# Folding the second layer norm around the FFN product, with Ln and Exp for the roots

**Profiler page.** One profiled execution on the slowest core, in us unless ns is written; L12 is line 12 of the kernel. 1 busy time (PEld: TensorE's weight loads), 2 busy tenths in 40 slices (PEclk: granted clock), 3 DMA queues, 4 the chain that ended last, 5 costly groups with the idle time before them and its releaser, 6 DMA issues.

```text
span 1145.2 us, 30133 instructions
## 1 busy us (share of the span) xinstructions
PE 1110.6 (97%) x11994; PEld 828.5 (72%) x11994; DVE 902.3 (79%) x2488; ACT 771.2 (67%) x1100; POOL 635.5 (55%) x347
## 2 busy tenths in 40 slices
PE   7899999999999999999999999999999999999987
PEld 5467677776867777686777768677776877778666
DVE  6677778777787878778787877878788787778896
ACT  5866576666767666776766767676676767667752
POOL 3455664565646456564655646465464656546562
PEclk8999999999999999999999999999999999999999
DMA  5387678787987878889787988979787786968962
GB/s 189 75 147 130 118 130 164 123 160 130 155 138 134 156 131 155 134 151 142 132 161 123 155 138 151 142 128 162 125 152 140 153 138 127 141 132 137 167 124 80
DMA packets 582507, 159.42 MB, mean 139 GB/s; under 512 B 574048, under 2 KB 580320, under 8 KB 582368
## 3 DMA queue, kind: packets, MB, share of 16 engines
q1 hardware_dynamic: 582368, 157.49, 78.1%
HBM read 12.71 MB, written 2.10 MB: 13 GB/s over the span
## 4 chain that ended last, share of the span: by engine, by line
PE 92%; DVE 4%; ACT 2%; issue 1%; DMA 0%; POOL 0%; DVEq 0%; ACTq 0%
PE m_ps L488 14%; PE s_ps L609 10%; PE s_ps L611 10%; PE s_ps L610 10%; PE z_ps L559 7%; PE z_ps L560 7%; PE z_ps L561 7%; PE m_ps L499 7%; PE o_ps L561 3%; PE o_ps L560 3%; PE o_ps L559 3%; PE z_ps L624 1%; PE s_ps L615 1%; PE z_ps L626 1%; PE z_ps L625 1%; PE o_ps L624 1%
## 5 line engine op out<-in xcount | busy, mean ns | idle before, releaser
L454 POOL TENSOR_TENSOR p_lo<-prob,p_hi 128x1280 f16<-128x1280 f32 (+15 forms) x256 | 573.2, 2255 | 459.8 <-ACT p_hi L739 459.8
L750 ACT ACTIVATE prob<-s_ps,exp_bias,c_score 128x1280 f32<-128x1280 f32 (+15 forms) x256 | 322.9, 1261 | 80.2 <-DVE exp_bias L929 80.2
L559 PE MATMUL z_ps<-pt_hi,v_hi 128*128 128x128 f16 x1600 | 281.1, 219 | 1.5 <-DVE acc L938 1.5
L561 PE MATMUL z_ps<-pt_hi,v_lo 128*128 128x128 f16 x1600 | 281.1, 219 | 0.0
L560 PE MATMUL z_ps<-pt_lo,v_hi 128*128 128x128 f16 x1600 | 281.1, 219 | 0.0
L739 ACT CAST p_hi<-prob 128x1280 f16<-128x1280 f32 (+15 forms) x256 | 279.6, 1092 | 1.7
L609 PE MATMUL s_ps<-k_hi,q_hi 128*128 128x512 f16 (+3 forms) x640 | 222.2, 347 | 2.0 <-issue 2.0
L610 PE MATMUL s_ps<-k_lo,q_hi 128*128 128x512 f16 (+3 forms) x640 | 222.1, 347 | 0.0
L611 PE MATMUL s_ps<-k_hi,q_lo 128*128 128x512 f16 (+3 forms) x640 | 219.6, 347 | 0.0
L923 DVE TENSOR_REDUCE neg_max<-s_ps 128x1 f32<-128x640 f32 (+7 forms) x256 | 192.4, 751 | 16.9 <-PE s_ps L615 13.0
L921 DVE TENSOR_REDUCE neg_max_half<-s_ps 128x1 f32<-128x1024 f32 x128 | 156.3, 1221 | 25.3 <-PE s_ps L611 23.4
(11 more groups left out here) (162 smaller groups left out, 2145.4 us busy)
## 6 DMA issues: line engine op xcount, KB each, us to landing
w_raw<-in_weights SPq DMA_DIRECT2D x16, 512.0 KB, 4.3
pt_hi<-p_hi SPq DMA_TRANSPOSE x256, 3.8
pt_lo<-p_lo SPq DMA_TRANSPOSE x256, 3.7
acc<-in_L_attn_x SPq DMA_DIRECT2D x4, 512.0 KB, 6.4
f_raw<-in_L_ffn_factors SPq DMA_DIRECT2D x1, 2048.0 KB, 9.1
out_x<-f_raw SPq DMA_DIRECT2D x16, 128.0 KB, 2.0
bias_row<-in_L_ffn_bias SPq DMA_DIRECT2D x1, 128.0 KB, 9.1
```

Of the source, the lines that this page charges most:

```text
L454: nc.gpsimd.tensor_tensor(out=p_lo[:, p_place(k), columns(k)], in0=prob[:, p_place(k), columns(k)], in1=p_hi[:, p_place(k), columns(k)], o ...
L559: mm(z_bank(k), v_hi[:, hp, b, :], pt_hi[:, pt, b0 + b, :], start=(b == 0), stop=False)
L561: last = mm(z_bank(k), v_lo[:, hp, b, :], pt_hi[:, pt, b0 + b, :], start=False, stop=(b == n - 1))
L750: nc.scalar.activation(prob[:, p_place(k), columns(k)], s_ps[:, :, :].rearrange("p b n -> p (b n)")[:, b0 * BANK:b0 * BANK + w], ACT.Exp, ...
```

**Old kernel.**

| | us |
|---|---|
| median of 3 runs | 1147.34 |
| lowest, highest | 1146.84, 1147.49 |
| profiled execution | 1146.95 |
| its span | 1145.2 |

**Reference program.**

```python
def _layernorm(x, axis=-1, eps=1e-05):
    m = jnp.mean(x, axis=axis, keepdims=True)
    v = jnp.var(x, axis=axis, keepdims=True)
    return (x - m) / jnp.sqrt(v + eps)
...
    mixed = jnp.einsum('btd,rde->bte', x, factors)
    mixed = mixed / math.sqrt(rank) + bias
...
    x = x + _L0_attn_ref(_layernorm(x, axis=-1), L0_attn_W_K, L0_attn_W_Q, L0_attn_W_V, L0_attn_W_O)
    x = x + _L0_ffn_ref(_layernorm(x, axis=-1), L0_ffn_factors, L0_ffn_bias)
```

**Patch.** The FFN is linear, so the normalised tile is no longer formed. The transposes take the accumulated tile itself. The mean is taken out by centring the summed factors once: a new piece in slot 1 of the last head multiplies them by a matrix of ones on PE, and DVE subtracts the scaled column means. The reciprocal root goes as a factor for each row into the result, times 8 ** -0.5. POOL writes tile plus bias into the result buffer instead of adding the bias in place. The reciprocal root is approximated as Exp(-0.5 * Ln(var)) on ACT, where it was a square root on ACT and a reciprocal on DVE, followed as before by one Newton step; for the second norm that step is on POOL, except for the last group, which stays on DVE. Groups are of two tiles, with the last two tiles by themselves. One table set that has both functions is loaded at the start by an instruction written by hand, and the short Exp that called its table back is gone. FFN step i moves from slot 12 + i to slot 8 + i of the last head, so that 15 steps lie in slots where 11 did. Steps from 9 on use the score banks of PSUM.

```diff
@@ -23,6 +23,7 @@
 QKV_DOWN = 2.0 ** -18
 P_SCALE = 2.0 ** 15
 EXPONENT_BITS = 0x7F800000
+LN_EXP_SET = 6
 def preln_attention_ffn(nc, x, weights, factors, bias, out):
...
@@ -38,10 +39,12 @@
     LAG_HI, LAG_PV, LAG_OUT = 1, 6, 7
-    LN2_PART = 4
-    LN2_LAG = LAG_OUT + LN2_PART - 1
-    FFN_LAG = LN2_LAG + 2
+
+    LN2_GROUPS = [(i, i + 2) for i in range(0, QT - 2, 2)] + [(QT - 2, QT - 1), (QT - 1, QT)]
+    FFN_LAG = LAG_OUT + 1
     FFN_IN_SLOTS = QT + LAG_OUT - FFN_LAG
+
+    FFN_IN_M = QT + 1 - FFN_LAG
     ORDER = [t for i in (6, 7, 0, 1, 2, 3, 5, 4) for t in (QT - 1 - i, i)]
...
@@ -67,7 +70,9 @@
         own = [p for p in own if p[1] < H]
         SLOT_PIECES[k] = range(len(PIECES), len(PIECES) + len(own))
         PIECES += own
-    assert len(set(PIECES)) == len(PIECES) == H * (len(HEAD_PIECES) + 2)
+    SLOT_PIECES[(H - 1) * QT + 1] = [len(PIECES)]
+    PIECES.append(("centre", H - 1, 0))
+    assert len(set(PIECES)) == len(PIECES) == H * (len(HEAD_PIECES) + 2) + 1
     def amax_slot(h):
         return {2: 9}.get(h, (h - 2) * QT + 2)
...
@@ -151,9 +156,13 @@
         i = k - (TILES - QT) - FFN_LAG
         return i if 0 <= i < FFN_IN_SLOTS else None
-    def ln2_position(k):
-        i = k - (TILES - QT) - LN2_LAG
-        return i if 0 <= i < QT - LN2_PART else None
+    def ln2_group(k):
+
+        i = k - (TILES - QT) - LAG_OUT
+        return [b for a, b in LN2_GROUPS].index(i + 1) if i + 1 in [b for a, b in LN2_GROUPS] else None
+
+    def group_of(i):
+        return [a <= i < b for a, b in LN2_GROUPS].index(True)
     def run_slots(slot):
         for k in range(TILES + LAG_OUT):
...
@@ -277,7 +284,7 @@
         def ffn_banks(i):
-            if i < FFN_IN_SLOTS:
+            if i < FFN_IN_M:
                 return m_ps[:, 0:D], m_ps[:, D:2 * D]
             return s_ps[:, i % 2, 0:D], s_ps[:, 2 + i % 2, 0:D]
...
@@ -351,10 +357,6 @@
             queue.wait_ge(newton_step, n + 3)
             engine.tensor_tensor(out=rstd[:, a:b], in0=nr[:, a:b], in1=rstd0[:, a:b], op=ALU.mult).then_inc(newton_step, 1)
-        def normalise(engine, xn, i, t, ready):
-            engine.tensor_scalar(out=xn[:, t, :], in0=acc[:, t, :], scalar1=mean_var[:, i, 0:1], scalar2=rstd[:, i:i + 1],
-                                 op0=ALU.subtract, op1=ALU.mult).then_inc(ready, 1)
-
         @block.sync
         def _(sp):
             def load_weights(h):
...
@@ -436,15 +438,25 @@
             first_newton(2)
             first_newton(3)
-            def residual(i):
+            def residual(k):
+
+                i = k - (TILES - QT) - LAG_OUT
                 if 0 <= i < QT:
-                    pool.wait_ge(xn2_ready, i + 1)
-                    nc.gpsimd.tensor_tensor(out=acc[:, ORDER[i], :], in0=acc[:, ORDER[i], :], in1=bias_row[:, :],
+                    pool.wait_ge(acc_added, tiles(k - LAG_OUT))
+                    if i == 0:
+                        pool.wait_ge(f_sum_step, R - 1)
+                    nc.gpsimd.tensor_tensor(out=res[:, ORDER[i], :], in0=acc[:, ORDER[i], :], in1=bias_row[:, :],
                                             op=ALU.add).then_inc(resid_ready, 1)
+
+            def second_newton(k):
+                n = ln2_group(k)
+                if n is not None and n + 1 < len(LN2_GROUPS):
+                    newton(nc.gpsimd, pool, NC + n, *LN2_GROUPS[n], float(R) ** -0.5)
             def slot(k):
                 if k + LAG_HI in SPLIT_AT:
                     weights_lo(SPLIT_AT[k + LAG_HI])
+                second_newton(k)
                 if exists(k):
                     old = last_of_pair_before(k, P_PAIRS)
                     if exists(old):
...
@@ -455,11 +467,9 @@
                                             in1=p_hi[:, p_place(k), columns(k)], op=ALU.subtract).then_inc(p_lo_ready, 1)
                 if QT <= k < QT + R - 1:
                     factor_sum(k - QT + 1)
-                residual(k - (TILES - QT) - LN2_LAG - 1)
+                residual(k)
             run_slots(slot)
-            for i in range(QT + LAG_OUT - LN2_LAG - 1, QT):
-                residual(i)
         @block.tensor
         def _(pe):
...
@@ -478,6 +488,10 @@
                     last = nc.tensor.transpose(to[:, 0:P], amax[:, :], ident32[:, :])
                 elif what == "spread":
                     last = mm(to[:, 0:4], spread32[:, :], top_diag[:, :], start=True, stop=True)
+                elif what == "centre":
+                    pe.wait_ge(f_sum_step, R - 1)
+                    for kd in range(KD):
+                        last = mm(to[:, 0:D], spread32[:, :], f_sum[:, kd, :], start=(kd == 0), stop=(kd == KD - 1))
                 elif what in "kq":
                     if (what, c) == ("k", 0):
                         pe.wait_ge(w_hi_done, h + 1)
...
@@ -563,17 +577,19 @@
                     last.then_inc(pv_done, 1)
             def turn_rows(i):
-                pe.wait_ge(xn2_ready, i + 1)
-                if i >= FFN_IN_SLOTS + 2:
+                pe.wait_ge(acc_added, TILES - QT + i + 1)
+                if i == FFN_IN_M:
+                    pe.wait_ge(exp_done, TILES)
+                if i >= FFN_IN_M + 2:
                     pe.wait_ge(x2t_ready, i - 1)
                 for kd in range(KD):
                     last = nc.tensor.transpose(ffn_banks(i)[0][:, kd * P:(kd + 1) * P],
-                                               xn2[:, ORDER[i], kd * P:(kd + 1) * P], ident32[:, :])
+                                               acc[:, ORDER[i], kd * P:(kd + 1) * P], ident32[:, :])
                 last.then_inc(x2_full, 1)
             def ffn_product(i):
                 pe.wait_ge(x2t_ready, i + 1)
-                if i >= FFN_IN_SLOTS + 2:
+                if i >= FFN_IN_M + 2:
                     pe.wait_ge(res_ready, i - 1)
                 for kd in range(KD):
                     last = mm(ffn_banks(i)[1], x2t[:, i % 2, kd, :], f_sum[:, kd, :], start=(kd == 0), stop=(kd == KD - 1))
...
@@ -581,7 +597,7 @@
             def ffn_step(i):
                 if i == 0:
-                    pe.wait_ge(f_sum_step, R - 1)
+                    pe.wait_ge(piece_lo_done, len(PIECES))
                 else:
                     ffn_product(i - 1)
                 turn_rows(i)
...
@@ -640,19 +656,19 @@
             run_slots(slot)
-            ffn_product(FFN_IN_SLOTS - 1)
-            pe.wait_ge(exp_done, TILES)
-            turn_rows(FFN_IN_SLOTS)
             for i in range(FFN_IN_SLOTS, QT):
-                if i + 1 < QT:
-                    turn_rows(i + 1)
-                ffn_product(i)
+                ffn_step(i)
+            ffn_product(QT - 1)
         @block.scalar
         def _(act):
+
+            nc.scalar.add_instruction(mybir.InstLoadActFuncSet(name=nc.get_next_instruction_name(), engine=mybir.EngineType.Activation,
+                                                               act_func_set_id=LN_EXP_SET))
+
             def piece_hi(i):
                 what, h, c = PIECES[i]
-                if what in ("max", "spread"):
+                if what in ("max", "spread", "centre"):
                     return
                 act.wait_ge(piece_full, i + 1)
                 if what == "v":
...
@@ -680,12 +696,14 @@
                     act.wait_ge(xt_full, KD * c + kd + 1)
                     nc.scalar.copy(xt_hi[:, kd, c * BANK:(c + 1) * BANK], x_ps[c][kd]).then_inc(xt_hi_done, 1)
-            def sqrt_var(call, a, b):
+            def approx_rstd(call, a, b):
                 act.wait_ge(var_ready, call + 1)
-                nc.scalar.activation(std[:, a:b], var_eps[:, a:b], ACT.Sqrt).then_inc(std_ready, 1)
-
-            def first_std(c):
-                sqrt_var(c, c * TPC, (c + 1) * TPC)
+                nc.scalar.activation(ln_var[:, a:b], var_eps[:, a:b], ACT.Ln).then_inc(ln_done, 1)
+                act.wait_ge(ln_done, call + 1)
+                nc.scalar.activation(rstd0[:, a:b], ln_var[:, a:b], ACT.Exp, scale=-0.5).then_inc(rstd0_ready, 1)
+
+            def first_rstd(c):
+                approx_rstd(c, c * TPC, (c + 1) * TPC)
             def head0_hi(what, c):
                 piece_hi(PIECES.index((what, 0, c)))
...
@@ -716,15 +734,16 @@
             head0_hi("q", 1)
             xt_hi_part(NC - 1)
-            def second_std(n):
-                sqrt_var(NC + n, n * LN2_PART, (n + 1) * LN2_PART)
+            def second_rstd(k):
+                n = ln2_group(k)
+                if n is not None:
+                    approx_rstd(NC + n, *LN2_GROUPS[n])
             def x2t_copy(i):
                 act.wait_ge(x2_full, i + 1)
-                if i < FFN_IN_SLOTS:
-                    if i > 0:
-                        act.wait_ge(res_ready, i)
-                else:
+                if i > 0 and i < FFN_IN_M:
+                    act.wait_ge(res_ready, i)
+                if i >= FFN_IN_M:
                     act.wait_ge(ffn_full, i - 1)
                 nc.scalar.copy(x2t[:, i % 2, :, :], ffn_banks(i)[0]).then_inc(x2t_ready, 1)
...
@@ -762,15 +781,11 @@
```

(77 more changed lines are left out.)

**Forecast.** The prediction took TensorE as the limit over most of the span, but not in the last head. Its terms, -6 -7 +5.4 -2 +1.1, gave about -8.5, taken as -7.5: 1139.8 us, range 1135.0 to 1144.0.

**Outcome.** The edit saved 0.96% of the run time.

| | before | after |
|---|---|---|
| median, us | 1147.09 | 1135.92 |
| lowest to highest | 1146.35 to 1147.49 | 1135.82 to 1135.96 |
| span of the profiled execution | 1145.2 | 1133.7 |

The changed kernel takes 0.9904 of the time before, with a 95% interval of 0.9892 to 0.9916: 11.2 us less. The spans differ by 11.5 us.

What follows compares the result with a forecast made beforehand.

Steps and rivals of the forecast that it cites:

- The tail: Last accumulation to last result: 11.3 us falls to about 5.3, about three products being left, so 6 us less.
- The slots that still compute scores: Scoring slots of the last head: 7 us less for normalisations, square root's detour and clock; 5.4 us more for moved FFN steps.
- The moved step: Four FFN steps move from the tail into the last head's scoring slots, at 1.35 us each, 5.4 us more.
- The lower clock: Scoring slots of the last head: less time at the lower clock, about 1 us less.
- the two stretched normalisations: DVE in the last head: normalisations of 2.65 and 2.11 us, less 0.4 each, give 4 us.
- The slots behind the last scores: Drain slots: the table load and shorter DVE chains, 2 us less.
- The centring product: An added product in a stretch where PE is full: 1.13 us more.
- The start: At the kernel's start Exp replaces a reciprocal: 0 us.
- The discount: On the whole sum: some idle time finds another owner, so about -8.5 us is taken as -7.5.
- The rival: Four earlier FFN steps keep PE, ACT and DVE waits alive; only about 1.5 us gained, 1145.8 us; no separate chance given.

**Why the time fell, and why the prediction was right in direction but small.**

The main cause: in the last head TensorE stood idle for 14.8 us from 1080 us to the end, and for 4.9 us after the change. Another 1.6 us, an estimate from the granted clock of the rows, went because the clock no longer fell: before, PE had been busy 0.97 of 4 us and then ran at a granted clock of 0.50 (1.2 GHz) from 1096 to 1098 us and of 0.72 to 1100 us; after, it is 1.00 throughout 1080 to 1110 us.

Two kinds of waits had held PE up, and the change removes both. The first are switches of ACT's table set, with the square root and reciprocal behind them: with only the roots changed the kernel took 1140.95 us, 5.5 us less than the kernel before beside it. Its granted clock from 1080 to 1110 us was 1.00 as well, so these 5.5 us hold the clock's part. The second are DVE's wide normalisations, some of which stood still until POOL's operation ended. With all but the roots changed the kernel took 1142.32 us, 4.2 us less. The intervals of the two overlap, so which is worth more is not shown. One of the normalisations of the kernel before, and POOL's operation beside it, which ends at 1112.51 us where the normalisation ends at 1112.66:

```profile
1110.47 2.19 DVE L355 TENSOR_SCALAR f_raw<-acc,mean_var,rstd 128x256 f32<-128x256 f32 x1
1109.40 3.11 POOL L454 TENSOR_TENSOR p_lo<-prob,p_hi 128x1536 f16<-128x1536 f32 x1 [6.16 <-ACT p_hi L739]
```

A wide subtract and multiply for each tile, put back into the changed kernel, costs 4.1 us; a row statistic of the same 0.4 us over the same data costs 0.1 us. It is the wait for POOL and not DVE's load that cost. The groups of two and the Newton steps on POOL were not tried by themselves.

The prediction was 1139.8 us, 7.5 less than before; measured were 1135.92 us, 11.2 less, inside the range of 1135.0 to 1144.0 but near its lower end. Its terms, one by one:

- **The tail, 6 us less.** The prediction counted from the last accumulation to the start of the last result, 11.3 us down to about 5.3. Measured 5.2, so 6.1 less; another 0.8 us went behind the last result, which makes 6.9 (14.72 to 7.84 us from the last accumulation to the end). But moving four FFN steps out of the tail is not by itself a gain: with the steps back in their old slots and all else of the change kept, the kernel took 1136.03 us, 0.1 us more. The tail grew by 3.7 us and the work ahead of it ended 3.2 us earlier. The prediction had this balance in its sum, as 6 less in the tail and 5.4 more in the slots.
- **The slots that still compute scores, 7 us less for waits and clock, 5.4 us more for the four moved steps, net -1.6.** This term was mis-sized most: 3.1 us less (34.81 to 31.67). The moved step was priced at 1.35 us; in the chain of waits after the change its product mostly takes 0.92 and its transposes 0.22 us, 1.14 in sum, so four cost about 4.6 us. The lower clock, priced at about 1 us, cost about 1.6. PE's idle time between 1080 and 1110 us, 5.9 us before, went to nothing. One item stood in the wrong place: of the two stretched normalisations counted here, the one of 2.11 us started at 1110.55 us, behind the last maximum at 1107.46. Its 1.7 us belong to the next stretch. The sum is the same, but it leaves this term 5.3 us for waits and clock, and what came was more than even the 7.
- **The slots behind the last scores, 2 us less.** Measured 2.45. With the misplaced normalisation it would have been 3.7, so the near agreement is luck.
- **The centring product, 1.13 us more.** From the start to slot 8 of the last head it is 0.97 us more. The product takes 1.08 us; without it the spans are 0.5 to 0.7 us shorter, and one trace is 0.92 us shorter from the slot ahead of it to the end. PE was full there, so most of it was paid.
- **The start, 0.** The half maximum of slot 0 of the last head starts at 1046.84 us where it was 1046.80: right.
- **The discount.** The terms summed to -8.5, and 1 us was taken off in the belief that some of the idle time would find another owner. In kind this happened: PE now waits 0.95 us for DVE at 1078.84 us, and from 1060 to 1080 us it is idle 0.7 us longer than before. But the 3.1 us above hold this wait already, and still exceed the term. The terms missed 0.9 + 1.5 + 0.45 + 0.15 = 3.0 us, which is the distance from -8.5 to the 11.5 us between the spans; the discount made it 4.
- **The rival, 1145.8 us: the four earlier steps keep the waits between PE, ACT and DVE alive.** It fell: it needed none of the 7 us in the scoring slots to come back.

What the prediction priced one by one, the two causes also share. With the roots alone changed, the normalisation that had taken 2.73 us took 1.44, and all of them ahead of the last group took 2.7 us beyond their usual length, where it had been 5.0, since the operations met at other times. This is read from one trace each, and how much of the 5.5 us it carries was not isolated.

The Trainium skill, in "ScalarE: Activation LUTs", section "Table sets: the hidden batching unit", says that exponential and logarithm share one set, while exponential and square root lie in different ones. This case's traces agree: nine table loads before, one after. In its section "What ACT_TABLE_LOAD costs" it gives about 1.28 us for a load and about 1.38 us more for a drain. The load is 1.283 us here in each case, but no such drain shows. In the timeline of ACT of the kernel before:

```profile
1104.38 0.19 ACT L750 ACTIVATION_READ_ACCUMULATOR prob<-s_ps,exp_bias,c_score 128x1 f32 x1
1104.59 1.28 ACT L685 ACT_TABLE_LOAD   x1
1105.88 0.21 ACT L685 ACTIVATE std<-var_eps 128x4 f32<-128x4 f32 x1
```

The read of the exponential's row sums ended at 1104.57 us, the load started 0.02 us later and the square root right behind it. The measured price of a switch on ACT is 1.3 us here.

**What to carry to other kernels.**

Where a pipeline's limiting engine runs dry for a stretch, look for what the engines beside it do only in that stretch: here a table switch for each group of tiles and a normalisation for each tile, neither of which showed among the costliest groups. Count the granted clock too: a gap in the limiting engine's work was followed by some us at the lower clock. Price moved work by the idle time at its new place; with the limiting engine full at both places, moving it gained nothing here. A short DVE operation that waits for POOL costs POOL's rest and not its own length (2.55 us where it takes 0.41 alone), so folding it into an instruction that reads PSUM, or doing it as another kind of operation, saves that wait as well.

**What the runs showed of the hardware.**

DVE's subtract and multiply from SBUF to SBUF, 128x256 in float32, takes 0.41 us alone and ends about 0.15 us behind POOL's operation when that is already running: 2.55 us at 1091.34 in the kernel with such operations put back, where POOL's ended at 1093.74 us and DVE's at 1093.89. Even an addition on 128x2 numbers waited. In the timeline of DVE of the changed kernel, twice long and once at its usual length:

```profile
1077.32 0.86 DVE L803 TENSOR_SCALAR var_eps<-mean_var 128x2 f32<-128x2 f32 x1
...
1094.56 0.91 DVE L803 TENSOR_SCALAR var_eps<-mean_var 128x2 f32<-128x2 f32 x1
...
1103.43 0.17 DVE L803 TENSOR_SCALAR var_eps<-mean_var 128x2 f32<-128x2 f32 x1
```

The second of them ends at 1095.47 us, 0.03 us behind this operation, in the timeline of POOL:

```profile
1094.28 1.16 POOL L466 TENSOR_TENSOR p_lo<-prob,p_hi 128x512 f16<-128x512 f32 x1
```

The row statistics from SBUF (0.39 to 0.43 us) and the results with one source in PSUM (0.47 to 0.49 us) kept their length beside the same operations of POOL. The Trainium skill, in "SBUF — State Buffer", section "SBUF: two separate sides", says that DVE and GpSimd take a shared pair of ports as an exclusive lock for a whole instruction, and that on DVE's side it is taken by operations in a two-port mode or, against a GpSimd operation that reads SBUF, with two SBUF inputs. The traces agree in what waited (the subtract and multiply and the small addition) and what did not (the row statistics and the results, which have one SBUF tensor each); in which mode an instruction ran, no trace here shows.
